# State sums copied out of PSUM by VectorE, and the second rotation pass moved between the chunks of state sums

**Profiler page.** The page is one execution under the profiler, slowest core; times in us unless marked ns, Lnnn a source line. Parts: engine busy times, 40 slices in busy tenths (PEclk is TensorE's granted clock), DMA queues, the critical chain, the costliest instruction groups (busy, mean ns, idle before and its releaser), DMA issues.

```text
span 520.0 us, 11448 instructions; the slowest of 8 cores (506.2 to 520.0 us)
## 1 busy us (share of the span) xinstructions
PE 414.1 (80%) x4082; PEld 330.0 (63%) x4082; DVE 323.5 (62%) x680; ACT 274.9 (53%) x452; POOL 188.8 (36%) x171
## 2 busy tenths in 40 slices
PE   0945964932875888878878788986999999999997
PEld 0312464911764676667656666775877888888886
DVE  3899910075698778898788888244547566654010
ACT  1421699546665568787787667412137555553000
POOL 0899966003092255577576455431000000000000
PEclk9986966965998899999999998997999999999999
DMA  7979960036015172546533671243000325410000
GB/s 168 323 210 268 312 237 3 4 54 209 0 43 203 38 234 101 164 116 202 171 147 79 184 224 20 32 136 127 2 0 6 118 83 172 154 42 3 30 22 32
DMA packets 20920, 60.78 MB, mean 117 GB/s; under 512 B 3744, under 2 KB 9728, under 8 KB 18176
## 3 DMA queue, kind: packets, MB, share of 16 engines
q1 hardware_dynamic: 20864, 60.04, 37.9%
HBM read 50.48 MB, written 9.56 MB: 115 GB/s over the span
## 4 chain that ended last, share of the span: by engine, by line
PE 44%; DVE 12%; issue 11%; ACT 5%; DMA 5%; SPq 1%; POOL 1%; DVEq 0%; ACTq 0%; POOLq 0%
PE m_pi L731 16%; PE m_nb L731 10%; PE m_pg L731 10%; DVE m_dec L1241 3%; PE m_py L731 3%; DMA m_rs<-scratch_rs 2%; DVE m_acc L1218 2%; PE m_pt L731 2%; DMA w_st<-in_W_in 2%; PE m_pt L789 1%; DVE m_xt L1227 1%; DVE m_acc L1211 1%; ACT m_yn_hi L1050 1%; ACT w_hi L439 1%; DVE m_dec L1235 1%
## 5 line engine op out<-in xcount | busy, mean ns | idle before, releaser
L731 PE MATMUL m_pi<-m_xsp,w_hi 128*128 128x257 f16 x576 | 100.8, 279 | 11.3 <-DVE m_acc L1218 7.8
L731 PE MATMUL m_pi<-m_xsp,w_lo 128*128 128x257 f16 x288 | 80.5, 279 | 0.0
L731 PEld LDWEIGHTS m_pi<-m_xsp,w_hi 128*128 128x128 f16 x576 | 54.7, 100 | 25.1 <-issue 15.7
L446 POOL TENSOR_TENSOR w_lo<-w_st,w_hi 128x1024 f16<-128x1024 f32 x18 | 45.7, 2541 | 39.3 <-ACT w_st L441 39.3
L231 PE MATMUL s_rot<-s_wd_in,s_had 128*128 128x512 f32 x64 | 35.1, 685 | 27.5 <-DMA s_wd_in<-scratch_turned 13.9
L731 PE MATMUL m_nb<-m_xsp,w_hi 128*128 128x257 f16 x256 | 44.1, 273 | 1.2 <-ACT m_xs L1187 1.1
L731 PE MATMUL m_pg<-m_xsp,w_hi 128*128 128x257 f16 x256 | 44.1, 273 | 0.0
L231 PEld LDWEIGHTS s_rot<-s_wd_in,s_had 128*128 128x128 f32 x64 | 11.7, 214 | 50.0 <-issue 50.0
L267 ACT ACTIVATE s_wd_out<-s_rot 128x512 f32<-128x512 f32 x32 | 22.0, 686 | 31.9 <-PE s_rot L231 31.9
L1235 DVE TENSOR_TENSOR_SCAN m_dec<-m_dec,m_nb 128x257 f32<-128x257 f32 x64 | 38.6, 663 | 0.0
L815 PE MATMUL m_py<-m_dec,m_xt 128*64 128x257 f32 x128 | 21.4, 397 | 21.6 <-DVE m_dec L1244 21.6
(11 more groups left out here) (328 smaller groups left out, 1156.9 us busy)
## 6 DMA issues: line engine op xcount, KB each, us to landing
m_dec<-scratch_decay SPq DMA_DIRECT2D x16, 772.0 KB, 5.7
w_st<-in_W_in SPq DMA_DIRECT2D x9, 1024.0 KB, 9.4
w_st<-in_W_ug SPq DMA_DIRECT2D x16, 512.0 KB, 6.1
s_wd_in<-in_W_down SPq DMA_DIRECT2D x4, 1024.0 KB, 12.6
scratch_turned<-s_wd_out SPq DMA_DIRECT2D x16, 256.0 KB, 5.7
s_wd_in<-scratch_turned SPq DMA_DIRECT2D x4, 1024.0 KB, 11.7
scratch_w_down<-s_wd_out SPq DMA_DIRECT2D x4, 1024.0 KB, 10.6
m_o_st<-in_W_out SPq DMA_DIRECT2D x8, 512.0 KB, 7.9
```

Of the source, the lines that this page charges most:

```text
L446: nc.gpsimd.tensor_tensor(lo, src, hi, ALU.subtract).then_inc(lo_done, 1)
L731: ins = nc.tensor.matmul(dst, lhs, rhs, start=start and k == first and m == 0, stop=end and k == stop - 1 and m == 2)
```

**Starting point.**

| what | us |
|---|---|
| median of 3 runs (lowest, highest) | 519.99 (518.81, 520.37) |
| the profiled execution, its own time | 521.56 |
| its span, slowest core (core 6) | 520.0 |
| spans of the eight cores | 506.2 to 520.0 |
| TensorE busy over the span | 414.1 (80%) |
| VectorE busy | 323.5 (62%) |
| ScalarE busy | 274.9 (53%) |
| GpSimd busy | 188.8 (36%) |

**Computes.**

```python
dtA = A * dt[:, None]
Ct = B[None] * C / (1.0 - dtA / 2) * dt[:, None]
dA = (1.0 + dtA / 2) / (1.0 - dtA / 2)
...
V = jnp.exp(dA_log[:, :, None] * l)
K = 2.0 * jnp.einsum('chn,hnl->chl', Ct, V).real
...
x = jax.nn.silu(x_gate) * x_up
x = fwht(x * SU_dp) / SCALE
x = x @ W_down.T * (Wscale_dp * SCALE)
...
h = _L0_tok_ref(x, L0_tok_log_dt, L0_tok_B_ri, L0_tok_inv_A_real, L0_tok_A_imag, 512)
h = jnp.concatenate([jnp.broadcast_to(cls_tok, (h.shape[0], 1, h.shape[2])), h], axis=1)
h = h + _L0_attn_ref(_layernorm(h, axis=-1), ...)
h = h + _L0_ffn_ref(_layernorm(h, axis=-1), ...)
```

**Patch.** VectorE now copies the sums of chunks 0, 1 and 2 and the second half of chunk 3's; ScalarE copies the first half of chunk 3's only. ScalarE does all 16 copies of the second rotation pass, then the split, then its half chunk. On TensorE the second pass no longer runs ahead of chunk 0: 8 of its matmuls stand between chunk 0 and chunk 1, and 8 between chunk 1 and chunk 2. The tensors, the number of copies and the matmuls stay as they were.

```diff
-TURNED = (16, 16, 16, 16)
+TURNED = (0, 8, 16, 16)
...
-            for n in range(PHI + TURNED[0]):
+            for n in range(PHI + PHI):
                 turned(n)
             keep["split"](act, "hi")
-            for c in range(CHUNKS):
-                if c:
-                    for n in range(TURNED[c - 1], TURNED[c]):
-                        turned(PHI + n)
-                act.wait_ge(summed, c + 1)
-                for q in range(4 if c < CHUNKS - 1 else 2):
-                    regroup(lambda dst, src: A(dst, src, ACT.Identity).then_inc(regrouped, 1), q, c)
+            act.wait_ge(summed, CHUNKS)
+            for q in range(2):
+                regroup(lambda dst, src: A(dst, src, ACT.Identity).then_inc(regrouped_last, 1), q, CHUNKS - 1)
...
             nc.vector.tensor_copy(ht[:, :, :, 0], bcast(cls[:, :], 2, NB)).then_inc(cls_done, 1)
-            dve.wait_ge(summed, CHUNKS)
-            for q in range(2, 4):
-                regroup(lambda dst, src: nc.vector.tensor_copy(dst, src).then_inc(regrouped_last, 1), q, CHUNKS - 1)
+            for c in range(CHUNKS):
+                dve.wait_ge(summed, c + 1)
+                for q in range(0 if c < CHUNKS - 1 else 2, 4):
+                    regroup(lambda dst, src: nc.vector.tensor_copy(dst, src).then_inc(regrouped, 1), q, c)
```

**Predicted.** TensorE was taken to bound the first block: 47.9 + 19.5 + 17.4 + 15.8 = 100.6 us, 102.9 with the half-chunk copy, against 107.2. That is 4.3 us less, taken as 4 in all: 516.0 us, range 512.5 to 520.0.

**Effect.** Change in run time: +1.2%.

The changed kernel took 526.67 us (median of 4 runs) against 520.18 us for the kernel before: 1.24% slower, ratio 1.0124 with a 95% interval of 1.0095 to 1.0152. (The 519.99 us of the first table is the median of the first three of the four runs before.) One of the four runs of the changed kernel, 534.52 us, fell into the slower state that some executions show, and the ratio leaves it out. The forecast was 516.0 us. The profiled execution has a span of 525.0 us on its slowest core, core 5, against 520.0.

What follows compares the result with a forecast made beforehand.

Steps and rivals of the forecast that it cites:

- the wait of 7.0 us ahead of chunk 2: First block, TensorE: chunk 2's 7.0 us wait for ScalarE goes, since VectorE copies chunks 0 and 1 in time.
- start chunk 0 at 47.9 and end at 100.6: First block, TensorE: starts chunk 0 2.8 us later than its rotation started; 47.9 + 19.5 + 17.4 + 15.8 = 100.6.
- the split slowed by half: First block, ScalarE: weight split stalled by half beside chunks 2 and 3, ending near 101 to 103, copies near 103 to 105.
- TensorE's sum: First block: chunks 0 and 1 19.5 us, rotation 17.4, chunks 2 and 3 15.8, from 47.9 to 100.6.
- the split start at 84.8: First block, ScalarE: split starts behind the last rotation copy, at 47.9 + 19.5 + 17.4 = 84.8 us.
- The strongest way to the other side: First block: split fully stalled to 104.7, copies and low parts end at 107 to 109, tables slowed too: 522 us.
- A slower kernel: Whole kernel: chance 0.12 of slower, against 0.72 for faster by over 0.3% and 0.16 for within 0.3%.
- the second block shift with the end of the first: Second block: moves with the first block's end, so the 4.3 us saved there (102.9 against 107.2) carries over.

**Why the prediction was wrong.**

The forecast was 516 us, 4 us less than before, and the kernel takes 526.67, 6.5 more. The change has two halves: the copies of the state sums go from ScalarE to VectorE, and the second rotation pass of the down-projection weights moves between the four chunks of state sums on TensorE. The main cause of the loss is the second half, the rotation's move. It pushed ScalarE's split of the input weights into high and low parts behind the last rotation copy and so beside chunks 2 and 3, whose matmuls read columns with 512 bytes between elements and nearly stop ScalarE's passes; and it put TensorE's end back. With the copies moved and the rotation left in its place the first block ended at 100.1 us, 7.0 less than the 107.1 of before; with the rotation moved as well it ended at 112.0. Of these 11.9 us some 6 are the held split and some 6 TensorE: TensorE had summed the last chunk at 102.8 us against 97.0 with the copies alone, and the block ended 9.2 us behind that and not 3.1 (all medians of eight cores). With the rows of the tables padded to 576 bytes, where the passes run freely, the whole change still cost 5.6 us of block end (102.8 against 97.2).

Point by point; the times are those of the profiled core:

- The prediction had the wait of 7.0 us ahead of chunk 2 vanish because VectorE copies in time. Right. VectorE copied chunk 0 from 64.4 to 69.5 us and chunk 1 from 79.3 to 84.4, and chunk 2 started at 88.3, behind the last rotation matmul. The copies alone brought the first block from 107.1 to 100.1 us.
- It had TensorE start chunk 0 at 47.9 and end at 100.6. That is three microseconds short. The start was 48.65. Chunks 0 and 1 and the two halves of the rotation took 39.7 us instead of 36.9: the rotation 18.5 instead of 17.4 (9.5 and 9.0), the chunks 21.2 instead of 19.5, with a pause of 3.94 us in chunk 1. Chunks 2 and 3 took 15.3 instead of 15.8. The sum is 103.6. Each half of the rotation now began at the lower of TensorE's two clock levels (granted clock 0.50, 1.2 GHz: all of 58 to 60 us and of 79.3 to 81.3), which the unbroken pass of before met once, at its start; ahead of the second half the clock had fallen from 1.00 to 0.50 within the pause in chunk 1.
- It had the split slowed by half while chunks 2 and 3 run, and ending near 101 to 103. This is the step that failed, and the larger part of the miss: the block should have ended at about 103 us and ended at 113.0; of the difference 3.0 are TensorE's sum and some 7 the split. The prediction took a mean as a rate: 20 us in the kernel before, for passes that take 9.1 us beside an idle TensorE. But in 6 of those 20 us TensorE stood still (1.7 and 2.2 us within the chunks, 2.3 behind chunk 1), and there the passes ran freely; just ahead of them, as chunk 0 began, three engines had stood in one instruction each for 3.5 to 3.9 us. Beside chunks 2 and 3 TensorE was busy without a break, ScalarE went at about a sixth of its speed by estimate, one pass took 8.24 us instead of 1.04, and the split ended at 110.37.
- It had the split start at 84.8, at once behind TensorE's last rotation matmul. It started at 90.64. TensorE was 3.5 us late at that point (88.3), and the last rotation copy, itself beside chunk 2, took 3.74 us instead of 0.60. The rows of before already had 1.9 us between the two (62.6 and 64.48), which the sum left out.
- The strongest way to the other side that the prediction named was the right one: the split stalled in full, then the copies and GpSimd's low parts behind it. It was priced at 522 us, with a block end of 107 to 109; the end was 113.0, by the late start above. The length that it gave the split, 19.9 us, came out at 19.7, by luck: before, the split worked in pauses; after, it was held for 13 us and then ran freely. A slower kernel had a chance of 0.12, and deserved more: that one pass took 4.27 us beside the matmuls and 1.06 without them stood in the profile of before.
- It had the second block shift with the end of the first. Right: 412.0 us against 412.3.

Left unsaid by the prediction was that the 7.0 us came from the copies alone. The rotation's move had no gain of its own in that sum, only the later start and the risk; taken apart, the two halves of the change would have been forecast apart.

What stays open: only distances of 512 and 576 bytes were tried, and whether the streamed columns or the weight loads hold the others up was not separated. What TensorE waited for in its pauses (put down to "issue", which is time without a wait that the profile shows) was not tried either.

**What to carry to other kernels.**

When work is moved in time, look at what will run beside it there, and read a stretched instruction finely before pricing it: if it ends about when another engine pauses, its mean mixes near-standstill and full speed, and next to a gapless stretch of the same matmuls it will hardly move (8.24 us here for a pass of 1.04). Where TensorE reads tables down a column, try rows that are not 512 bytes long: 64 bytes of padding a row took the first block of the unchanged kernel from 107.1 to 97.2 us, where the better half of the change took it to 100.1. And take a change with two halves as two sums.

**What the runs showed of the hardware.**

- Matmuls of 64x32 float32 that read columns with elements 512 bytes apart nearly stopped wide passes of ScalarE (8.24 us instead of 1.04), a pass of GpSimd (3.92 us instead of 1.27) and a small copy of VectorE (3.75 us; 0.17 to 1.28 in the padded kernels). With 576 bytes ScalarE's passes had means of 1.04 to 1.07 us. The Trainium skill, "SBUF — State Buffer", section "Who interferes with whom", has it that only the port pair shared by VectorE and GpSimd causes contention and that TensorE and ScalarE share their ports with nobody; this case's traces differ, and the measurement decides.
- Not everything was held: the 32x128 copies out of PSUM took 5.05 to 5.06 us for 16 on VectorE both beside rotation matmuls and beside chunk 3. VectorE's 128x512 passes over columns of other chunks stayed at 0.69 us beside chunk 0 in the changed kernel, while two of GpSimd's there took 2.75 and 2.61 instead of 1.26. That the hold depends on which part of the 512 bytes is touched would be one reading; it was not tested.
- The distance also costs TensorE itself: matmul records of 318 ns against 250, weight loads of 220 against 154. And the clock was not what limited these matmuls: where they ran without a pause, the kernel before shows 80 records in 2 us at a granted clock of 0.50 and 81 at 1.00, and the padded kernel before 118 at 0.50 and 120 at 1.00.
- TensorE paused within chunks, for 3.94 us in chunk 1 of the changed kernel while the DMA engines were busy at a share of 0.9 to 1.0. The Trainium skill, "Runtime: NRT & Kernel Launch", section "Instruction fetch mechanics", has each sequencer fetch its next instructions by a DMA queue of its own; the profile lists such a queue, but no run here shows that the pause was a late fetch. Busy DMA engines are not needed for a pause: the padded kernel before paused for 1.34 us within chunk 1 at a DMA share of 0.00 to 0.03.
